# GNN layers on one core: more picked tiles in the later layers, node rows split behind the node network, layer 0's parameters set early

## The chip, the cores and the metric

One NeuronCore of a Trainium2 chip runs the whole kernel. The metric is the device time of one execution in microseconds, given as the median of several runs. A profile is one further execution, recorded by the hardware profiler.

## What is computed

A graph with N = 5000 nodes, E = 165000 edges sorted by target, and rows of 64 floats. After a layer norm and an encoder, four convolutions run, then a last convolution of another kind. One convolution, with `ea` the encoded edge attributes:

```
m = relu(x[src] + ea) + EPS
logits = m * t
mx = segment_max(logits, dst);  e = exp(logits - mx[dst])
denom = segment_sum(e, dst)
agg = segment_sum(m * e / denom[dst], dst)
h = agg + x
h = relu(layernorm(h @ W1 + b1));  out = h @ W2 + b2
```

Layers 1 to 3 take `h = relu(layernorm(x))` in and add their result to `x`. The last part is `x + segment_sum(feat[dst] * weight, src)`.

## The kernel before

**Windows.** The edges lie in two halves (partitions 0 to 63 and 64 to 127, one partition per feature). A window holds 1536 edges of each half, as 12 columns of 128. A layer has 52 full windows, worked off in a loop of 26 pairs, and 4 half windows behind it. All five engines run their own program and wait for each other by semaphores; the order on each engine is that of the code.

**One window.** GpSimd gathers the source rows of the node table `h_tab`: 24 indirect DMAs of 128 rows into `xg` (line 813). TensorE's `forward` (lines 850 to 892) turns them into PSUM (`zl`, line 888). In layer 0 it first turns the raw edge attributes (862), ScalarE copies them (`at`, 1007), TensorE encodes them (869), ScalarE copies the result (1010), which is also stored as `feat`; later layers load `feat` and ScalarE puts it into `zl` (1027). ScalarE's `logits` then makes `keep` (1013), three pieces of `u` (1016) and `zl` in SBUF (1020). VectorE's `window` (1138 to 1163) copies the next index list first (`next_lists`, 1136; it releases the gathers of the window after the next), then runs two scans for the segment maximum (1143, 1144), a step and a copy to `wmax` (1147, 1148), the difference (1149), for which ScalarE takes the exponential (1042, 1043), and two scans for the sums `den` and `num` (1155, 1159), each followed by a copy of its last column to `carry` (1162, 1163). TensorE's `back` (906 to 920) turns the sums (918), ScalarE empties them (`st_all`, 1035), SyncE stores them. On TensorE the loop's order is `forward` of the next window, `back` of this one, `select` of the one after the next (lines 929 to 934). Rows gathered or picked in one period are used in the next.

**Picked tiles.** Of a window's 24 columns some need no gather. For each a one-hot tile `hot[n]` (125 x 40 x 128, fp8, 625 KB) says which node each edge takes, and `select` (894 to 904) multiplies its 40 pieces with `hb`, the node rows as three bf16 parts: 40 matmuls and 40 weight loads per tile. ScalarE copies the result (`hx`, 1051) and `forward` adds it (880). VectorE makes a tile once (`make_hot`, 1165 to 1176; the comparison is line 1174), behind the window's work, in layer `MADE_IN[n]`; SyncE stores it in `hot_tab` (`keep_hot`, 717) and loads it in later layers (`load_hot`, 709) as soon as TensorE has done with the tile of the window before. `HOT` says how many tiles each layer picks.

```
HOT = [0, 2, 2, 2]
MADE_IN = [0, 0]
```

**Between layers** lies the node network: 10 chunks of 4 tiles, handed between TensorE, ScalarE and VectorE (VectorE's part from line 1284). In layers 0 to 2 ScalarE also makes the first bf16 part of each chunk's rows (1116) and VectorE the other two (1310 to 1312), among the chunks.

**Start.** VectorE prepares the run lists (1208 to 1223), clears `x_acc` (1233), adds the bias to `xin` (1235), and sets the layer's parameters, `tcur` last (1241 to 1254).

## Time and profile before

| | |
|---|---|
| median of 3 runs | 12004.82 us (11995.02 to 12009.29) |
| profiled execution | 12019.62 us, its span 12017.9 us |
| mean granted clock of TensorE | 0.693 of full speed |
| busy: TensorE, VectorE, ScalarE, GpSimd | 49%, 55%, 27%, 54% |
| loop of layer 0, of layers 1 to 3 (first to last index copy) | 202.2 to 2555.5; 2837.5 to 4984.7, 5248.7 to 7396.6, 7660.7 to 9804.3 us |
| last part begins | about 9984 us |

In rows of a timeline the first number is the start in us from the beginning of the span, the second the time of the instruction or of a run of equal ones (the last number is then how many), PE is TensorE, DVE VectorE, ACT ScalarE, POOL GpSimd, SP SyncE. A bracket gives the idle time of that engine just before and what ended it; "issue" stands for a wait that ends at no event in the profile, "remote" for one whose releaser the profile does not know. Ends of matmuls are modelled.

### The profile page before, as it was taken

To read this page: it belongs to the slowest core of one execution; us is meant where nothing else is said; L and a number is where in the kernel's file an instruction comes from. 1 tells how busy PE (TensorE), PEld (TensorE's weight loads), DVE (VectorE), ACT (ScalarE), POOL (GpSimd) and SP (SyncE) were. 2 spreads that over 40 slices of the span, in tenths; PEclk is the share of its full clock that TensorE was granted. 3 is DMA by queue.
4 is the path that set the end of the run, shared out by engine and by line. 5 is a ranking of instruction groups with operands and counts; after the bars stand their busy time and mean duration, and the time that the engine had idled before them with its cause. 6 is when DMAs were issued, how large, how long until landed. Compare 5 with 4: busy or idle time off the path is not lost. (4 is left out here: it accounts for less than half of the span.)

```text
span 12017.9 us, 108305 instructions
## 1 busy us (share of the span) xinstructions
PE 5831.7 (49%) x31762; PEld 4084.9 (34%) x31762; DVE 6593.7 (55%) x8324; ACT 3300.0 (27%) x4956; POOL 6511.6 (54%) x6157
## 2 busy tenths in 40 slices
PE   2333333344444444444444444444444447888887
PEld 1222222233333333333333333333333334444443
DVE  5666666664444444444444445444444456899887
ACT  1232323333223222333332223322333232111110
POOL 5545454444444444444444444444444445888887
PEclk6666666666666666666666666666666667999998
DMA  5434343432333333323333333233333334555554
GB/s 141 129 122 133 122 133 124 131 128 81 118 118 116 118 116 116 111 80 116 117 116 116 118 117 116 77 115 116 117 117 116 115 120 86 100 94 102 98 96 85
DMA packets 839892, 1354.59 MB, mean 113 GB/s; under 512 B 499870, under 2 KB 555900, under 8 KB 838154
## 3 DMA queue, kind: packets, MB, share of 16 engines
q1 hardware_dynamic: 523256, 1135.94, 27.0%
q0 software_dynamic: 312640, 214.30, 11.9%
q10 hardware_dynamic: 3916, 3.40, 0.1%
q8 instruction: 36, 0.59, 0.0%
q14 instruction: 44, 0.36, 0.0%
HBM read 806.66 MB, written 546.46 MB: 113 GB/s over the span
## 5 line engine op out<-in xcount | busy, mean ns | idle before, releaser
L813 POOL DMA_INDIRECT xg<-h_tab,idx x4656 | 4457.5, 957 | 4584.3 <-DVE idx L1136 3084.3
L902 PE MATMUL turn<-hb,hot 125*128 125x192 bf16 x12480 | 1852.4, 294 | 3030.4 <-issue 2969.0
L902 PEld LDWEIGHTS turn<-hb,hot 125*128 125x128 fp8e4 x12480 | 1309.8, 114 | 3563.5 <-issue 3523.1
L1136 DVE COPY idx<-idx_full 128x24 int32 x208 | 37.1, 178 | 4356.0 <-ACT zl L1020 4355.7
L1482 POOL DMA_INDIRECT acc<-vm,tgt x1026 | 1601.7, 1561 | 342.0 <-issue 286.6
L1051 ACT ACTIVATE hx<-turn 128x384 bf16<-128x384 f32 x156 | 76.5, 490 | 3744.7 <-PE turn L902 3563.1
L918 PE MATMUL turn<-ident,den 128*128 128x128 f32 x2592 | 487.5, 332 | 934.0 <-ACT st_all L1035 867.7
L1035 ACT ACTIVATE st_all<-turn 128x512 f32<-128x512 f32 (+1 forms) x1344 | 747.7, 576 | 395.4 <-PE turn L918 298.4
L1555 PE MATMUL zl<-spreadz,lo_hot 128*128 128x512 f32 x1620 | 775.6, 616 | 93.1 <-DVE spreadz L1731 93.1
L869 PE MATMUL zl<-at,attrW 128*128 128x512 f32 x336 | 314.9, 1049 | 1014.8 <-ACT at L1007 888.8
L1731 DVE TENSOR_TENSOR spreadz<-turn,hi_hot 128x2560 f32<-128x2560 f32 x270 | 762.7, 2825 | 54.9 <-ACT gh L1616 12.8
L1143 DVE TENSOR_TENSOR_SCAN rx<-rp,carry,zl 128x1536 f32<-128x1536 bf16 (+1 forms) x224 | 739.7, 3302 | 27.9 <-ACT zl L1020 15.5
L1155 DVE TENSOR_TENSOR_SCAN den<-keep,start,rx 128x1536 f32<-128x1536 bf16 (+1 forms) x224 | 739.1, 3300 | 28.5 <-issue 3.9
L1159 DVE TENSOR_TENSOR_SCAN num<-keep,start,rx 128x1536 f32<-128x1536 bf16 (+1 forms) x224 | 739.0, 3299 | 7.9
L1144 DVE TENSOR_TENSOR_SCAN segmax<-rp,rx 128x1536 f32<-128x1536 bf16 (+1 forms) x224 | 725.6, 3239 | 7.6
L918 PEld LDWEIGHTS turn<-ident,den 128*128 128x128 f32 x2592 | 389.4, 221 | 986.3 <-ACT st_all L1035 912.3
L1016 ACT ACTIVATE u<-zl,attrB 128x512 f32<-128x512 f32 (+1 forms) x672 | 647.7, 1102 | 58.2 <-remote 49.2
L918 PE MATMUL turn<-ident,num 128*128 128x128 f32 x2592 | 603.5, 409 | 40.8 <-issue 17.5
L1174 DVE TENSOR_TENSOR hot<-rx,hot_src 128x5120 fp8e4<-128x5120 f32 x104 | 566.2, 5487 | 16.4 <-issue 15.8
L918 PEld LDWEIGHTS turn<-ident,num 128*128 128x128 f32 x2592 | 489.4, 223 | 118.6 <-ACT st_all L1035 67.4
L888 PE MATMUL zl<-ident,xg 128*128 128x128 f32 x2436 | 460.8, 342 | 132.3 <-issue 93.3
L1555 PE MATMUL rx<-spreadz,lo_hot 128*128 128x512 f32 x1080 | 507.5, 592 | 0.0
(275 smaller groups left out, 8137.5 us busy)
## 6 DMA issues: line engine op xcount, KB each, us to landing
sums<-st_all SPq DMA_DIRECT2D x208, 1536.0 KB
hot<-hot_tab SPq DMA_DIRECT2D x312, 625.0 KB
ea<-feat SPq DMA_DIRECT2D x158, 768.0 KB
srcB<-src_flat SPq DMA_DIRECT2D x108, 768.0 KB
rp<-run_pen SPq DMA_DIRECT2D x210, 384.2 KB
xg<-h_tab,idx POOLq DMA_INDIRECT x4656
hot_tab<-hot SPq DMA_DIRECT2D x104, 625.0 KB
run_head<-zeros SPq DMA_DIRECT2D x216, 192.0 KB
```

Of the source, the lines that this page charges most:

```text
L813: g_.indirect_dma_start(xg[b][:, k, h, :], None, h_tab[:, :], bass.IndirectOffsetOnAxis(ap=idx[b][:, h, k:k + 1] if small is None else idx ...
L902: ins = pe.matmul(picked[:, :, n % 2, :], hot[n][0:PN, t_, :], hb[0:PN, t_, :, :], start=t_ == 0, stop=t_ == NT - 1, skip_group_check=True)
L918: ins = pe.transpose(ps[6 + (b + r) % 2][:, j * P:(j + 1) * P], sum_v[:, gr * gt + j, :], ident[:, :])
L1016: a.activation(u[b][:, 0:width].rearrange("c (p k) -> c k p", k=NG * gt)[:, gr * gt:(gr + 1) * gt, :], ps[gr][:, 0:gt * P].rearrange("c (k ...
L1035: a.activation(st[b].rearrange("p h k c -> p k h c")[:, gr * gt:(gr + 1) * gt, :, s_ * D:(s_ + 1) * D], ps[6 + (b + r) % 2][:, 0:gt * P].r ...
L1143: link(v.tensor_tensor_scan(rx[:, 0:width], rp[b][:, 0:width], zl[:, 0:width], carry[:, 0:1], ALU.min, ALU.max))
L1144: v.tensor_tensor_scan(segmax[:, 0:width][:, ::-1], rp[b][:, 1:width + 1][:, ::-1], rx[:, 0:width][:, ::-1], -BIG, ALU.min, ALU.max).then_ ...
L1155: v.tensor_tensor_scan(den[b][:, 0:width], keep[b][:, 0:width], rx[:, 0:width], start2[:, 0:1], ALU.mult, ALU.add).then_inc(den_ok, 1)
L1159: v.tensor_tensor_scan(num[b][:, 0:width], keep[b][:, 0:width], rx[:, 0:width], start2[:, 1:2], ALU.mult, ALU.add).then_inc(sums_ok, 1)
L1482: g_.indirect_dma_start(acc[i][:, :], bass.IndirectOffsetOnAxis(ap=tgt[b][:, t_:t_ + 1], axis=0), vm[b][:, t_, :], None, compute_op=ALU.ad ...
L1555: ins = pe.matmul(bank[:, :], lo_hot[b][:, n, :], z[:, part * 512:(part + 1) * 512], start=False, stop=True, skip_group_check=True)
L1731: v.tensor_tensor(spreadz[(XT * b + n) % 2][:, :, :], rows_bank[2][:, at_:at_ + D].unsqueeze(1).broadcast_to([P, NT, D]), hi_hot[b][:, n, ...
```

## The change

1. `HOT` becomes `[0, 2, 3, 4]` and `MADE_IN` `[0, 0, 1, 2]`: a third picked tile in layers 2 and 3, made in layer 1, and a fourth in layer 3, made in layer 2. The room for both is that of `at`, which only layer 0 uses. The semaphores of the tiles become one for loads and one for stores: `select` waits for all tiles of its window before the first.
2. In layer 0 `window` copies the next index list behind the difference; in the other layers it stays first. The copy to `wmax` goes behind the difference in all layers.
3. `den` and `num` share one buffer, and one copy takes both last columns to `carry`.
4. The rows are split into three parts behind the network, in two pieces of 24 and 16 tiles: ScalarE copies a piece and makes its first part, VectorE the other two.
5. Layer 0's parameters and `tcur` are set ahead of the run lists. Clearing `x_acc` is dropped; adding the bias to `xin`, and setting `x_acc`, go to the start of layer 0's node network.

```diff
-HOT = [0, 2, 2, 2]
-MADE_IN = [0, 0]
+HOT = [0, 2, 3, 4]
+MADE_IN = [0, 0, 1, 2]
...
-            at = [sb(f"at{i}", [P, NG, GC], F32, c) for i in range(2)]
+            with ExitStack() as first_layer:
+                at = [sb(f"at{i}", [P, NG, GC], F32, first_layer) for i in range(2)]
+            hot_later = [sb(f"hot{n}", [P, NT, P], F8, c) for n in range(2, 4)]
+            src_later = [[sb(f"hot_src{n}_{i}", [P, P], F32, c) for i in range(2)] for n in range(2, 4)]
...
-            den = [sb(f"den{i}", [P, W], F32, c) for i in range(2)]
-            num = [sb(f"num{i}", [P, W], F32, c) for i in range(2)]
+            sums2 = [sb(f"sums2_{i}", [P, 2, W], F32, c) for i in range(2)]
+            den, num = ([x[:, n, :] for x in sums2] for n in range(2))
...
+            SPLIT = [l + 1 < L and HOT[l + 1] > 0 for l in range(L)]
+            SPLIT_ROOMS = [(rx.rearrange("p (t d) -> p t d", d=D), slice(0, W // D)),
+                           (turn.rearrange("p (t d) -> p t d", d=D), slice(W // D, NT))]
...
-            def hot_uses(l, n, w):
-                return FULLW * sum(HOT[m] > n for m in range(l)) + w
+            def out_count(l, w):
+                return 16 + 16 * (FULLW * sum(len(made(m)) for m in range(l)) + len(made(l)) * w)
+
+            def in_count(l, w):
+                return 16 * (FULLW * sum(HOT[0:l]) + HOT[l] * (w + 1))
...
                     def load_hot(l, w):
                         for n in range(HOT[l]):
-                            if isinstance(w, int) and w == 0:
-                                sp.wait_ge(hot_out[n], 16 * FULLW + 16)
+                            if isinstance(w, int) and w == 0 and n == 0:
+                                sp.wait_ge(hot_out, out_count(l, 0))
                             if not (isinstance(w, int) and w == 0):
                                 sp.wait_ge(hot_ps, ps_count(l, w - 1, n))
-                            sp.dma_start(hot_words[n][0:PN, :], hot_tab[n][w]).then_inc(hot_in[n], 16)
+                            sp.dma_start(hot_words[n][0:PN, :], hot_tab[n][w]).then_inc(hot_in, 16)
...
                     def select(g, w, l, b):
                         for n in range(HOT[l]):
-                            pe.wait_ge(hot_in[n], 16 * hot_uses(l, n, w) + 16)
+                            if n == 0:
+                                pe.wait_ge(hot_in, in_count(l, w))
+                                pe.sem_inc(load_go, 1)
...
-                                a.activation(hb[:, cs, 0, :], h_cur[:, cs, :], ACT.Relu)
                                 a.activation(h_cur[:, cs, :], h_cur[:, cs, :], ACT.Relu).then_inc(h_ok, 1)
+                        if SPLIT[l]:
+                            a.wait_ge(h_ok, base + MC)
+                            for bank, ts_ in SPLIT_ROOMS:
+                                a.activation(bank, h_cur[:, ts_, :], ACT.Copy)
+                                a.activation(hb[:, ts_, 0, :], h_cur[:, ts_, :], ACT.Copy).then_inc(split_ok, 1)
...
-                        if width == W:
+                        if width == W and l:
                             next_lists(w + 2, b)
                         link(v.tensor_tensor_scan(rx[:, 0:width], rp[b][:, 0:width], zl[:, 0:width], carry[:, 0:1], ALU.min, ALU.max))
                         v.tensor_tensor_scan(segmax[:, 0:width][:, ::-1], rp[b][:, 1:width + 1][:, ::-1], rx[:, 0:width][:, ::-1], -BIG,
                                              ALU.min, ALU.max).then_inc(max_ok, 1)
                         v.wait_ge(max_ok, g + 1 + M0)
                         v.tensor_scalar(step[:, :], segmax[:, 0:1], carry[:, 0:1], 0.0, ALU.subtract, ALU.max)
+                        v.tensor_tensor(rx[:, 0:width], segmax[:, 0:width], zl[:, 0:width], ALU.subtract).then_inc(diff_ok, 1)
+                        if width == W and not l:
+                            next_lists(w + 2, b)
                         v.tensor_copy(wmax[:, w:w + 1] if isinstance(w, int) else wmax[:, bass.ds(w, 1)], segmax[:, 0:1])
-                        v.tensor_tensor(rx[:, 0:width], segmax[:, 0:width], zl[:, 0:width], ALU.subtract).then_inc(diff_ok, 1)
                         v.wait_ge(diff_ok, g + 1 + D0)
                         link(v.tensor_copy(carry[:, 0:1], segmax[:, width - 1:width]))
...
-                        link(v.tensor_copy(carry[:, 1:2], den[b][:, width - 1:width]))
-                        link(v.tensor_copy(carry[:, 2:3], num[b][:, width - 1:width]))
+                        link(v.tensor_copy(carry[:, 1:3], sums2[b][:, :, width - 1]))
...
                     def make_hot(g, w, i, l, b):
                         link = Chain(v, list_step, LIST_STEPS + MADE_BEFORE[l] + w)
                         if made(l):
                             v.wait_ge(out_lists, 16 * 6)
+                            if l:
+                                for half in range(2):
+                                    v.wait_ge(feat_out[half], 16 * PAIRS + FT0)
+                                    v.sem_inc(gather_go, 1)
                             link(v.tensor_copy(rx[:, 0:NT], code[:, :]))
+                            v.wait_ge(hot_src_in[b], src_count(l, i))
+                            v.sem_inc(gather_go, 1)
+                            v.wait_ge(hot_out, out_count(l, w))
+                            v.sem_inc(gather_go, 1)
                         for n in made(l):
-                            v.wait_ge(hot_src_in[b], src_count(l, i))
-                            v.wait_ge(hot_out[n], 16 * w + 16)
-                            v.sem_inc(gather_go, 1)
                             v.tensor_tensor(hot[n][:, :, :], rx[:, 0:NT].unsqueeze(2).broadcast_to([P, NT, P]),
                                             hot_srcB[n][b].unsqueeze(1).broadcast_to([P, NT, P]), ALU.is_equal, saturate=False
...
+                    def begin(l):
+                        link = layer_links[l]
+                        v.memset(carry[:, 0:1], -BIG)
+                        v.memset(carry[:, 1:4], 0.0)
+                        v.tensor_copy(W1c[:, :], W1s[:, bass.ds(l, 1), :].rearrange("k l m -> k (l m)"))
+                        v.tensor_copy(W2c[:, :], W2s[:, bass.ds(l, 1), :].rearrange("k l m -> k (l m)"))
+                        v.wait_ge(ha_ok, MC * l + 1)
+                        v.tensor_copy(ncur[:, 0:1, :], nGs[:, bass.ds(l, 1), :])
+                        v.tensor_copy(ncur[:, 1:2, :], nBs[:, bass.ds(l, 1), :])
+                        v.tensor_copy(lncur[:, 0:1], lnGs[:, bass.ds(l, 1)])
+                        v.tensor_copy(lncur[:, 1:2], lnBs[:, bass.ds(l, 1)])
+
+                        link(v.tensor_copy(tcur[:, 0:1], ts[:, bass.ds(l, 1)]))
+                        v.tensor_scalar(tcur[:, 1:2], tcur[:, 0:1], EPS, None, ALU.mult).then_inc(tcur_ok, 1)
+
+                    def add_bias(l):
+                        v.tensor_tensor(x_acc[:, :, :], x_acc[:, :, :], b2s[:, bass.ds(l, 1), :].broadcast_to([P, NT, D]),
+                                        ALU.add)
+
+                    begin(0)
...
-                    v.memset(x_acc[:, :, :], 0.0)
-                    v.wait_ge(fx_in, 16)
-                    v.tensor_tensor(xin[:, :, :], xin[:, :, :], linbs.unsqueeze(1).broadcast_to([P, NT, D]), ALU.add
-                                    ).then_inc(lin_ok, 1)
-                    v.wait_ge(lin_ok, 1)
...
+                        if l:
+                            begin(l)
+                            add_bias(l)
+                        link = layer_links[l]
...
+                        if not l:
+                            v.wait_ge(fx_in, 16)
+                            v.tensor_tensor(xin[:, :, :], xin[:, :, :], linbs.unsqueeze(1).broadcast_to([P, NT, D]), ALU.add
+                                            ).then_inc(lin_ok, 1)
+                            v.tensor_copy(x_acc[:, :, :], b2s[:, 0:1, :].broadcast_to([P, NT, D])).then_inc(lin_ok, 1)
+                            v.wait_ge(lin_ok, 2)
+                        for k in range(MC + 3):
...
-                            if k > 3 and SPLIT[l]:
-                                cs = slice((k - 4) * MT, (k - 3) * MT)
-                                v.wait_ge(h_ok, base + k - 3)
-                                link(v.tensor_tensor(h_rest[:, :, :], h_cur[:, cs, :], hb[:, cs, 0, :], ALU.subtract))
-                                link(v.tensor_copy(hb[:, cs, 1, :], h_rest[:, :, :]))
-                                v.tensor_tensor(hb[:, cs, 2, :], h_rest[:, :, :], hb[:, cs, 1, :], ALU.subtract).then_inc(hb_ok, 1)
-                            if 2 < k < MC + 3:
+                            if k > 2:
...
+                        for n, (bank, ts_) in enumerate(SPLIT_ROOMS if SPLIT[l] else []):
+                            v.wait_ge(split_ok, 2 * l + n + 1)
+                            link(v.tensor_tensor(bank, bank, hb[:, ts_, 0, :], ALU.subtract))
+                            link(v.tensor_copy(hb[:, ts_, 1, :], bank))
+                            v.tensor_tensor(hb[:, ts_, 2, :], bank, hb[:, ts_, 1, :], ALU.subtract).then_inc(hb_ok, 1)
```

The order on two engines, from the built programs.

TensorE in the loop of layer 3, from the end of one `select` to the end of the next (turn is the PSUM bank that `select` and `back` write; ISA and REGISTER_ALU are waits and counters). Before:

```order
L918 MATMUL turn<-ident,den 128x128 x8
L915 REGISTER_ALU
L918 MATMUL turn<-ident,den 128x128 x4
L914 REGISTER_ALU
L915 REGISTER_ALU
L918 MATMUL turn<-ident,num 128x128 x4
L915 REGISTER_ALU
L918 MATMUL turn<-ident,num 128x128 x4
L915 REGISTER_ALU
L918 MATMUL turn<-ident,num 128x128 x4
L896 ISA
L898 REGISTER_ALU
L902 MATMUL turn<-hb,hot 128x3x64 x80
```

After:

```order
L928 MATMUL turn<-ident,sums_0 128x128 x8
L925 REGISTER_ALU
L928 MATMUL turn<-ident,sums_0 128x128 x4
L924 REGISTER_ALU
L925 REGISTER_ALU
L928 MATMUL turn<-ident,sums_0 128x128 x4
L925 REGISTER_ALU
L928 MATMUL turn<-ident,sums_0 128x128 x4
L925 REGISTER_ALU
L928 MATMUL turn<-ident,sums_0 128x128 x4
L905 ISA
L908 REGISTER_ALU
L912 MATMUL turn<-hb,hot 128x3x64 x80
L908 REGISTER_ALU
L912 MATMUL turn<-hb,hot 128x3x64 x80
```

The select has 160 matmuls instead of 80, in two rounds of two tiles with a counter between, behind the same transposes; 12 matmuls take its rows instead of 6, and the last group of gathered columns has 2 instead of 3.

VectorE in a window of layer 0, around the index copy. Before:

```order
L1136 COPY idx<-idx_full 128x24
L1143 SCALAR_TENSOR_TENSOR rx<-rp,carry,zl 128x1536
L85 ISA
L1144 SCALAR_TENSOR_TENSOR segmax<-rp,rx 128x1536
L1147 TENSOR_SCALAR step<-segmax,carry 128x1
L1148 ISA
L1148 COPY wmax<-segmax 128x1
L1149 TENSOR_TENSOR rx<-segmax,zl 128x1536
L1151 COPY carry<-segmax 128x1
```

After:

```order
L1157 SCALAR_TENSOR_TENSOR rx<-rp,carry,zl 128x1536
L85 ISA
L1158 SCALAR_TENSOR_TENSOR segmax<-rp,rx 128x1536
L1161 TENSOR_SCALAR step<-segmax,carry 128x1
L1162 TENSOR_TENSOR rx<-segmax,zl 128x1536
L1150 ISA
L1150 COPY idx<-idx_full 128x24
L1165 ISA
L1165 COPY wmax<-segmax 128x1
L1167 COPY carry<-segmax 128x1
```

The index copy and the copy to wmax stand behind the two scans, the step and the difference.

## Rows read from the trace of the kernel before

**Rows 1.** The page: costliest groups of instructions (columns as the page explains: busy, mean | idle before).

```profile
L902 PE MATMUL turn<-hb,hot 125*128 125x192 bf16 x12480 | 1852.4, 294 | 3030.4 <-issue 2969.0
```

**Rows 2.** Timeline of ScalarE, two windows of layer 2.

```profile
6000.03 0.49 ACT L1051 ACTIVATE hx<-turn 128x384 bf16<-128x384 f32 x1 [24.14 <-PE turn L902]
...
6042.33 0.49 ACT L1051 ACTIVATE hx<-turn 128x384 bf16<-128x384 f32 x1 [23.92 <-PE turn L902]
```

**Rows 3.** Timeline of GpSimd in the first of them: first and last of 22 gathers.

```profile
6007.77 0.95 POOL L813 DMA_INDIRECT xg<-h_tab,idx  x1 [15.13 <-DVE idx L1136]
...
6034.20 0.95 POOL L813 DMA_INDIRECT xg<-h_tab,idx  x1 [0.30 <-issue]
```

**Rows 4.** Timeline of VectorE there: the index copy.

```profile
6006.60 0.18 DVE L1136 COPY idx<-idx_full 128x24 int32 x1 [22.60 <-ACT zl L1020]
```

**Rows 5.** Timeline of TensorE there: selects of two windows.

```profile
6010.73 5.32 PE L902 MATMUL turn<-hb,hot 125*128 125x192 bf16 x48
...
6033.63 0.32 PE L902 MATMUL turn<-hb,hot 125*128 125x192 bf16 x1 [1.78 <-issue]
...
6039.23 3.06 PE L902 MATMUL turn<-hb,hot 125*128 125x192 bf16 x18 [0.36 <-issue]
...
6081.56 3.36 PE L902 MATMUL turn<-hb,hot 125*128 125x192 bf16 x20 [0.35 <-issue]
```

**Rows 6.** Timeline of TensorE at the end of layer 1, behind 12 gathers.

```profile
4972.69 5.43 PE L902 MATMUL turn<-hb,hot 125*128 125x192 bf16 x47 [0.52 <-issue]
```

**Rows 7.** Stretches: length, busy time of each engine, granted clock, DMA share, GB/s.

```profile
6000.00:6006.00 6.00, 2.65 (x25) 2.20 (x23) 0.00 (x0) 5.93 (x6) 0.00 (x0) 1.00 0.32 132
4972.69:4978.00 5.31, 5.31 (x48) 5.17 (x49) 5.28 (x3) 0.00 (x0) 0.00 (x0) 0.73 0.63 205
```

**Rows 8.** Timelines of VectorE, ScalarE and GpSimd in one window of layer 0.

```profile
1033.77 0.18 DVE L1136 COPY idx<-idx_full 128x24 int32 x1 [14.78 <-ACT zl L1020]
...
1040.89 1.75 DVE L1149 TENSOR_TENSOR rx<-segmax,zl 128x1536 f32<-128x1536 f32 x1
...
1054.35 10.89 DVE L1174 TENSOR_TENSOR hot<-rx,hot_src 128x5120 fp8e4<-128x5120 f32 x2 [0.38 <-issue]
1080.42 0.18 DVE L1136 COPY idx<-idx_full 128x24 int32 x1 [15.18 <-ACT zl L1020]
...
1069.28 1.08 ACT L1007 ACTIVATE at<-turn 128x512 f32<-128x512 f32 x2 [21.45 <-remote]
...
1061.34 0.96 POOL L813 DMA_INDIRECT xg<-h_tab,idx  x1 [0.30 <-issue]
...
1063.86 0.95 POOL L813 DMA_INDIRECT xg<-h_tab,idx  x1 [0.30 <-issue]
```

**Rows 9.** Timeline of ScalarE in the first window of layer 0.

```profile
200.35 1.64 ACT L1020 ACTIVATE zl<-u,tcur 128x1536 f32<-128x1536 f32 x1
...
225.30 0.60 ACT L1010 ACTIVATE at<-zl 128x512 f32<-128x512 f32 x1 [4.35 <-remote]
...
240.70 1.63 ACT L1020 ACTIVATE zl<-u,tcur 128x1536 f32<-128x1536 f32 x1
```

**Rows 10.** Timelines of ScalarE and VectorE at the start.

```profile
189.17 1.08 ACT L1007 ACTIVATE at<-turn 128x512 f32<-128x512 f32 x2 [97.92 <-DVE tcur L1254]
...
169.35 1.75 DVE L1223 SCALAR_TENSOR_TENSOR hi_t<-x_acc,hi_t 108x1536 f32<-108x1536 f32 x1
...
202.17 0.18 DVE L1136 COPY idx<-idx_full 128x24 int32 x1 [13.03 <-ACT zl L1020]
```

**Rows 11.** Stretches, as in rows 7: node networks of layers 0 and 3.

```profile
2652.60:2764.70 112.10, 63.99 (x368) 56.76 (x368) 61.01 (x149) 48.16 (x222) 38.49 (x40) 0.68 0.20 63
9883.00:9984.00 101.00, 60.21 (x368) 53.03 (x368) 51.52 (x122) 47.72 (x221) 38.45 (x40) 0.70 0.22 69
```

**Rows 12.** Timelines of TensorE and VectorE at the start of layer 1.

```profile
2773.02 7.63 PE L902 MATMUL turn<-hb,hot 125*128 125x192 bf16 x65 [15.68 <-DMA hot<-hot_tab]
...
2837.54 0.18 DVE L1136 COPY idx<-idx_full 128x24 int32 x1 [68.03 <-ACT zl L1020]
```

More of the change, by code:

```diff
@@ L534, in gnn @@
             src_t = node_room[0:ROWS, 0:W]
-            hot_cols = sb("hot_cols", [ROWS, max(1, *ROUNDS), P], F32, c)
+            hot_cols = sqjunk.rearrange("p t d -> p (t d)").bitcast(F32).rearrange("p (r e) -> p r e", e=P)[0:ROWS, 0:max(ROUNDS), :]
             with ExitStack() as lists_room:
@@ L542, in gnn @@
             hb = sb("hb", [P, NT, 3, D], BF16, c)
-            hot = [sb(f"hot{n}", [P, NT, P], F8, c) for n in range(NHOT)]
+            hot = [sb(f"hot{n}", [P, NT, P], F8, c) for n in range(2)] + hot_later
             hot_words = [x.rearrange("p t e -> p (t e)").bitcast(I32) for x in hot]
-            hot_srcB = [[sb(f"hot_src{n}_{i}", [P, P], F32, c) for i in range(2)] for n in range(NHOT)]
+            hot_srcB = [[sb(f"hot_src{n}_{i}", [P, P], F32, c) for i in range(2)] for n in range(2)] + src_later
             hx = [sb(f"hx{i}", [P, max(1, *ROUNDS), 3, 2, D], BF16, c) for i in range(2)]
-            h_rest = sb("h_rest", [P, MT, D], F32, c)
             off_t = x_acc.rearrange("p t d -> p (t d)")[0:ROWS, 0:W]
@@ L573, in gnn @@
             hot_src_in = [sem(f"hot_src_in{i}") for i in range(2)]
-            hot_out, hot_in = ([sem(f"{name}{n}") for n in range(NHOT)] for name in ("hot_out", "hot_in"))
+            hot_out, hot_in, split_ok = sem("hot_out"), sem("hot_in"), sem("split_ok")
             LAST_LISTS = sum(E - h * HALF - FULLW * W - s * W // 2 > 0 for s in range(LAST) for h in range(2))
@@ L724, in _ @@
                     sp.sem_inc(tab_out, 16)
-                    for n in range(NHOT):
-                        sp.sem_inc(hot_out[n], 16)
+                    sp.sem_inc(hot_out, 16)
                     load(0, 0, 0, True)
@@ L924, in layer @@
                         if HOT[l]:
-                            pe.wait_ge(hb_ok, MC * l)
+                            pe.wait_ge(hb_ok, 2 * l)
                         select(g0, 0, l, 0)
@@ L1132, in _ @@
                     v.sem_inc(diff_ok, D0)
-                    STEPS = 6
+                    STEPS = 5
                     def next_lists(w, b):
@@ L1197, in _ @@
                     v.memset(hinT[D:D + 1, :], 1.0)
+                    PER_LAYER = [9 + MC * 4 + (4 if SPLIT[l] else 0) for l in range(L)]
+                    layer_links = [Chain(v, node_step, sum(PER_LAYER[0:l])) for l in range(L)]
+                    def begin(l):
[15 more added lines that the diff above has]
+                    begin(0)
                     def by_edge(t):
@@ L1229, in _ @@
                     assert link.n == LIST_STEPS, link.n
-                    SPLIT = [l + 1 < L and HOT[l + 1] > 0 for l in range(L)]
-                    PER_LAYER = [9 + MC * (6 if SPLIT[l] else 4) for l in range(L)]
                     v.wait_ge(pads_ok, 5)
-                    v.memset(x_acc[:, :, :], 0.0)
-                    v.wait_ge(fx_in, 16)
-                    v.tensor_tensor(xin[:, :, :], xin[:, :, :], linbs.unsqueeze(1).broadcast_to([P, NT, D]), ALU.add
-                                    ).then_inc(lin_ok, 1)
-                    v.wait_ge(lin_ok, 1)
                     v.wait_ge(idx_full_in, 16 * 6)
                     for l in range(L):
-                        link = Chain(v, node_step, sum(PER_LAYER[0:l]))
-                        v.memset(carry[:, 0:1], -BIG)
-                        v.memset(carry[:, 1:4], 0.0)
-                        v.tensor_copy(W1c[:, :], W1s[:, bass.ds(l, 1), :].rearrange("k l m -> k (l m)"))
-                        v.tensor_copy(W2c[:, :], W2s[:, bass.ds(l, 1), :].rearrange("k l m -> k (l m)"))
-                        v.wait_ge(ha_ok, MC * l + 1)
-                        v.tensor_copy(ncur[:, 0:1, :], nGs[:, bass.ds(l, 1), :])
-                        v.tensor_copy(ncur[:, 1:2, :], nBs[:, bass.ds(l, 1), :])
-                        v.tensor_copy(lncur[:, 0:1], lnGs[:, bass.ds(l, 1)])
-                        v.tensor_copy(lncur[:, 1:2], lnBs[:, bass.ds(l, 1)])
-                        v.tensor_tensor(x_acc[:, :, :], x_acc[:, :, :], b2s[:, bass.ds(l, 1), :].broadcast_to([P, NT, D]),
-                                        ALU.add)
-                        link(v.tensor_copy(tcur[:, 0:1], ts[:, bass.ds(l, 1)]))
-                        v.tensor_scalar(tcur[:, 1:2], tcur[:, 0:1], EPS, None, ALU.mult).then_inc(tcur_ok, 1)
+                        if l:
+                            begin(l)
+                            add_bias(l)
+                        link = layer_links[l]
                         with v.Fori(0, FULL_PAIRS) as i:
@@ L1284, in _ @@
                         v.wait_ge(out_lists, 16 * 6)
-                        for k in range(MC + 4 if SPLIT[l] else MC + 3):
+                        if not l:
[5 more added lines that the diff above has]
+                        for k in range(MC + 3):
                             if k < MC:
@@ L1767, in _ @@
                                     rx[:, 0:1024].rearrange("p (t d) -> p t d", d=D), ALU.add).then_inc(lin_ok, 1)
-                    v.wait_ge(lin_ok, 2)
+                    v.wait_ge(lin_ok, 3)
                     for n in range(ACCS):
```

4 lines of the change are left out of this document (2 added, 2 removed).

## Prediction

> **What bounds the kernel now.** I read the page first, for its costliest groups with the idle time ahead of them, then the timeline of one window of layer 2 engine by engine, then the same for layer 0, for the start and for the stretch between two layers. On the page the reader is to see that TensorE is idle for 3030.4 us ahead of its 12480 select matmuls, and that nearly all of it is put down to "issue": it waited for no event that the profile shows [rows 1].
>
> One period of layer 2 runs from one copy of the picked rows (hx) to the next, 6000.03 to 6042.33, 42.30 us [rows 2]. It falls into four pieces. ScalarE does hx, keep, u and zl, VectorE then copies the next index list, and GpSimd starts its first gather at 6007.77: 7.74 us [rows 2 to 4]. Its 22 gathers follow at an even pitch, the last starting at 6034.20: 26.43 us, so 26.43/21 = 1.26 us each [rows 3]. TensorE is the interesting one: of the window's 80 select matmuls 48 run in 5.32 us, then single ones follow 1 to 3 us apart, 14 in all, and only from 6039.23, 5.03 us after the last gather was started, do the last 18 run in 3.06 us [rows 5]. The next hx follows 3.10 us after that start. 7.74 + 26.43 + 5.03 + 3.10 = 42.30. The following window closes with 20 in 3.36 us [rows 5]. So TensorE all but stands still while gathers are under way, and whatever it has not got through before then is added to the end of the period. The rows gathered in a period are used a period later; the gathers are on the path only through this standstill.
>
> Layer 0 picks nothing and shows the same thing at another place: ScalarE's second copy of turned edge attributes starts 21.45 us late, at 1069.28, 5.42 us after the last of 24 gathers [rows 8]. VectorE's period there is 1033.77 to 1080.42, 46.65 us [rows 8].
>
> The profiled execution took 12019.62 us, 14.8 us over the median of 12004.82; sums are made against the former and brought down by 14.8 at the end. About 0.2% (24 us) is what a measurement can tell from no change.
>
> **The change, part by part.**
> *Third and fourth tile.* Layer 2 loses one gather per window and layer 3 two: -1.26 and -2.52 us. TensorE gains 40 and 80 matmuls. They stand at the end of the select, so if 62 or 60 of a window's matmuls come ahead of the closing run, as now, the closing run grows from 18 to 20 matmuls to 58 to 60 in layer 2 and 98 to 100 in layer 3. What such a run costs the trace shows twice: 47 in 5.43 us where only half as many gathers held it up [rows 6], 65 in 7.63 us at a layer's start [rows 12]; 0.116 and 0.117 us each. I take 0.10 us for matmuls beyond 47, because the clock, 0.73 in the mean over those 47 [rows 7], is still on its way up, with ends of 0.117 and 0.08 (0.08 scales 0.116 by 0.73). Layer 2: 5.43 + 12 x 0.10 = 6.6 us instead of about 3.2, less 1.26, +2.1 us a window. Layer 3: 5.43 + 52 x 0.10 = 10.6, less 3.2 and 2.52, +4.9. Times 50 loop windows: +105 and +245, **+350 us**, with ends of about +300 and +410. The further hot loads (625 KB, 132 GB/s [rows 7], so 4.7 us each) cost nothing: each is released when its tile's matmuls of the window before are done, which the longer closing run staggers, so the last one still starts at the end of the run, as now. If they all started there instead, the third and fourth would come 4.7 and 9.5 us later, and would meet the gathers; I keep half of the first in the range. The extra copy of hx and its matmuls lie beside ScalarE's keep.
>
> *Making the tiles.* VectorE makes one more tile per window in layers 1 and 2. One takes 10.89/2 = 5.45 us [rows 8], and VectorE idles 22.60 us in such a window [rows 4], so 0 us, 5.45 x 50 = 272 us per layer if that cover were gone. GpSimd's gathers keep their pitch, 1061.34 to 1063.86 in two steps, while VectorE makes tiles from 1054.35 for 10.89 us [rows 8]. The Trainium skill ("SBUF — State Buffer", "SBUF: two separate sides") says that the port pair of VectorE and GpSimd is an exclusive lock, and warns that descriptors for GpSimd's transfers can starve under a VectorE instruction. By that rule the 100 makings would hold up the gathers, some +545 us; the unchanged pitch speaks against it (the time would be 12860). SyncE gets one more store and one column load per window and waits for the new tile ahead of its next loads; those loads are used a window later, so I take +5 us for all, with ends 0 and +50.
>
> *Layer 0's index copy* moves from ahead of the first scan to behind the difference at 1040.89, which takes 1.75 us: the copy comes at 1042.6 instead of 1033.77, and the gathers 8.9 us later in the window [rows 8]. Before them, TensorE and ScalarE get 8.9 us more without gathers. This can go three ways. The kernel's first window of layer 0, whose attributes had been turned ahead of its gathers, needs 240.70 - 200.35 = 40.35 us from zl to zl [rows 9], 6.3 less than 46.65. If on the contrary ScalarE's later copies still wait for the gathers' end, that end is 8.9 us later and what remains after it perhaps 2 us shorter: +7. Between them the transposes of the sums, which now meet no gathers at a window's end, take the room that the forward part gains. I take 0, with -6.3 and +7 as the ends; these are rivals below.
>
> *Layer 0's parameters first.* ScalarE's first copy of layer 0 waits 97.92 us for tcur, until 189.17, and the first window begins at 202.17, 13.0 us later [rows 10]. VectorE's list work ends at 169.35 + 1.75 = 171.1 [rows 10], so the earliest start is some 175 (-27). Gathers of the first windows may hold TensorE up there as they do later, which could cost most of the 13 us that follow the first copy (-14). I take **-20**. The adds on xin and x_acc, 2.8 us each, reappear at the start of layer 0's node network: +3 (0 to +6).
>
> *Rows split behind the network.* With the split among the chunks the network takes 112.10 us, in layer 3, which has none, 101.00 [rows 11]: -11 in each of three layers, **-33 us**. The split itself, about 10 us of copies and subtractions, then lies beside the loads of the first tiles, for which TensorE waits 15.68 us [rows 12], and beside the back-to-back gathers, behind which VectorE idles 68.03 us [rows 12]. Without that cover it would give back 10 of the 11. The merged carry copy and the order of wmax are hidden: VectorE idles 22.60 us behind them [rows 4].
>
> *Layer prologues:* 2 and 4 gathers fewer, 80 and 160 matmuls more: +3 in all.
>
> Sum: +350 + 5 + 0 - 20 + 3 - 33 + 3 = +308; 12019.6 + 308 - 14.8 = 12313, say **12315 us**. With the ends of the tiles and one microsecond either way in layer 0 the forecast's own range is 12200 to 12440.
>
> **Rivals.**
> *B, layer 0 runs ahead.* As its first window: -6.3 x 51 = -321, 11995 us. For it: there ScalarE's copies got through one by one while gathers ran, with waits of 4.35 us and the like [rows 9]. Against: no sums were being turned or stored yet.
> *C, faster: the added matmuls find room.* If the singles in the standstill, or the time ahead of it, take them all, the tiles bring only their gathers: -1.26 x 50 - 2.52 x 50 = -189 instead of +350, 11775 us. It decides once the closing run stays at 20. Against: 62 and 60 of 80 come before the closing run in the two windows shown, and the time ahead of the standstill does not grow.
> *D, layer 0 waits for later gathers:* +7 x 51 = +357, 12670 us. For it: the 21.45 us wait ends with the gathers, wherever they lie.
> *B and C together:* 11455.
> *The parts that should help do nothing* (xin late, the split uncovered): +50 on any of these; small.
>
> **How the numbers follow.** Forecast 0.38, B 0.24, C 0.13, D 0.17, B and C 0.05, anything else (the port rule among it) 0.03. The range from 11760 to 12600 takes in forecast, B and C whole and the nearer half of D, and leaves out some 0.17. Faster by over 0.2%: C, B with C, and nearly half of B (0.11), with 0.01 of the rest: 0.30. Within 0.2%: 0.05 of B and 0.01 of the forecast: 0.06. Slower: 0.64.
>
> **What would show it.** In layer 2 a select with 47 or 48 quick matmuls, a dozen singles, a closing run of 58 to 60 near 6.6 us and a period near 44.4; in layer 3 a run near 100 in 10.6 us and 47.2. In layers 0 and 1 periods of 46.6 and 42.4. First window near 182; networks near 101 us. The forecast is wrong if the closing run is not longer, if the standstill itself ends sooner than 5 us after the gathers, or if layer 0's period leaves 46.6 by more than a microsecond.

## The result, and the profile after

The changed kernel takes 12257.19 us (median of 8 runs, 12240.57 to 12279.81) against 12004.73 us (8 runs): ratio 1.0213, 95% interval 1.0202 to 1.0224, so 2.1% slower. Its profiled execution has a span of 12288.3 us, 270.4 more than the kernel before.

The page of the kernel after, costliest groups, with [rows 1] for comparison:

```profile
L912 PE MATMUL turn<-hb,hot 125*128 125x192 bf16 x18720 | 2368.1, 283 | 3011.7 <-issue 2883.8
```

There are half again as many select matmuls (18720 against 12480), and the idle time ahead of them has hardly changed (3011.7 us against 3030.4).

Stretches of the kernel after, from the first to the last zl of each layer (columns as in [rows 7]):

```profile
168.80:2544.00 2375.20, 850.25 (x4754) 605.21 (x4754) 1535.91 (x816) 769.63 (x1040) 1197.89 (x1254) 0.62 0.39 133
2737.20:4960.80 2223.60, 947.09 (x6247) 742.71 (x6247) 1259.91 (x760) 678.15 (x816) 1095.73 (x1148) 0.66 0.39 132
5150.30:7476.00 2325.70, 1121.99 (x8491) 910.73 (x8491) 1259.81 (x760) 694.77 (x868) 1047.97 (x1098) 0.70 0.41 139
7666.70:10134.30 2467.60, 1325.68 (x10582) 1105.11 (x10582) 963.82 (x656) 703.80 (x868) 1000.08 (x1048) 0.69 0.38 129
```

The same stretches of the kernel before:

```profile
200.40:2638.30 2437.90, 898.68 (x4754) 615.97 (x4754) 1548.55 (x868) 754.68 (x1040) 1190.98 (x1248) 0.62 0.40 128
2835.70:5048.60 2212.90, 964.36 (x6229) 740.06 (x6226) 970.98 (x710) 679.07 (x817) 1095.56 (x1148) 0.65 0.35 116
5246.90:7459.90 2213.00, 961.73 (x6230) 737.53 (x6227) 971.19 (x710) 678.72 (x816) 1095.53 (x1148) 0.66 0.35 116
7658.90:9867.70 2208.80, 966.12 (x6228) 740.71 (x6225) 971.19 (x710) 678.65 (x816) 1095.64 (x1148) 0.65 0.35 116
```

These rows say where the time went: layer 3 +258.8, layer 2 +112.7, layer 1 +10.7, layer 0 -62.7. The first zl comes 31.6 us earlier, and the three stretches between the layers are shorter by 4.2, 8.8 and 8.3. The last part is longer by 3.8, which no step of the change explains. All of it makes +270.4.

One window of layer 2 in the kernel after, timelines of TensorE, GpSimd and ScalarE, for [rows 2, 3, 5]:

```profile
6002.85 5.08 PE L912 MATMUL turn<-hb,hot 125*128 125x192 bf16 x46
...
6028.49 0.32 PE L912 MATMUL turn<-hb,hot 125*128 125x192 bf16 x1 [1.79 <-issue]
6029.89 8.35 PE L912 MATMUL turn<-hb,hot 125*128 125x192 bf16 x64 [1.08 <-issue]
...
5999.88 0.95 POOL L821 DMA_INDIRECT xg<-h_tab,idx  x1 [18.34 <-DVE idx L1150]
...
6025.06 0.95 POOL L821 DMA_INDIRECT xg<-h_tab,idx  x1 [0.30 <-issue]
...
5996.91 1.63 ACT L1030 ACTIVATE zl<-u,tcur 128x1536 f32<-128x1536 f32 x1
...
6038.27 0.33 ACT L1061 ACTIVATE hx<-turn 128x192 bf16<-128x192 f32 x1 [3.86 <-PE turn L912]
...
6042.90 1.63 ACT L1030 ACTIVATE zl<-u,tcur 128x1536 f32<-128x1536 f32 x1
```

46 matmuls start quickly and 10 singles follow. TensorE runs on at 6029.89, 4.83 us after the last of 21 gathers started, and then has 64 left, which take 8.35 us where 18 to 20 took 3.1 to 3.4. This closing run is one of the longest: over the windows of the loop it has 60 to 66 matmuls and takes 7.0 us in the mean, where the kernel before needs 3.4. ScalarE's second copy of hx waits for their end, and everything else follows as before. From zl to zl this window takes 45.99 us; the mean over the loop is 44.45 us against 42.12 before.

In layer 3 (TensorE and ScalarE, kernel after) the closing run shown has 100 matmuls, and its period from zl to zl is 47.77 us; over the loop the run has 99 to 105 matmuls and takes 11.0 us in the mean:

```profile
8644.71 11.22 PE L912 MATMUL turn<-hb,hot 125*128 125x192 bf16 x100 [0.38 <-issue]
...
8613.09 1.63 ACT L1030 ACTIVATE zl<-u,tcur 128x1536 f32<-128x1536 f32 x1
...
8660.86 1.63 ACT L1030 ACTIVATE zl<-u,tcur 128x1536 f32<-128x1536 f32 x1
```

Layer 0 no longer has one period but mostly two kinds in turn, with some windows between them. ScalarE and GpSimd of the kernel after:

```profile
1155.94 1.63 ACT L1030 ACTIVATE zl<-u,tcur 128x1536 f32<-128x1536 f32 x1
...
1184.15 1.63 ACT L1030 ACTIVATE zl<-u,tcur 128x1536 f32<-128x1536 f32 x1
...
1236.52 1.08 ACT L1017 ACTIVATE at<-turn 128x512 f32<-128x512 f32 x2 [26.39 <-remote]
...
1245.53 1.64 ACT L1030 ACTIVATE zl<-u,tcur 128x1536 f32<-128x1536 f32 x1
...
1167.38 0.95 POOL L821 DMA_INDIRECT xg<-h_tab,idx  x1 [14.77 <-DVE idx L1150]
...
1202.30 0.95 POOL L821 DMA_INDIRECT xg<-h_tab,idx  x1 [4.99 <-DVE idx L1150]
```

28.2 us from zl to zl where the forward part got through ahead of the gathers, then 61.4 us where ScalarE's copies waited 26.39 us for the end of a run of gathers that had hardly a gap in it (4.99 us). Over the first 51 periods the mean is 44.6 us, before 46.0.

The network of layer 1 in the kernel after, and the start (ScalarE's first copy, VectorE's first scan), for [rows 10, 11]:

```profile
4975.80:5077.40 101.60, 59.88 (x368) 52.56 (x368) 51.38 (x122) 44.67 (x211) 38.59 (x40) 0.70 0.22 69
```

```profile
157.81 0.60 ACT L1017 ACTIVATE at<-turn 128x512 f32<-128x512 f32 x1 [65.77 <-remote]
...
172.83 3.42 DVE L1157 TENSOR_TENSOR_SCAN rx<-rp,carry,zl 128x1536 f32<-128x1536 bf16 x1 [0.25 <-DVE hi_t L1267]
```

Without the split the network takes 101.6 us. At the start ScalarE no longer waits for tcur, and VectorE goes from its lists to the first scan with 0.25 us between.

### The profile page after: what moved, and what is told of

The parts are those of the page before. It is cut to its first block and busy times, and to the rows that moved or that the text cites. A ratio compares the mean times of both kernels' runs of the same rounds, so it can differ in the third digit from the quotient of the medians.

```text
span 12288.3 us, 123584 instructions
## 1 busy us (share of the span) xinstructions
PE 6264.0 (51%) x38470; PEld 4602.0 (37%) x38470; DVE 7136.4 (58%) x8236; ACT 3357.7 (27%) x5032; POOL 6371.5 (52%) x6001
## 5 line engine op out<-in xcount | busy, mean ns | idle before, releaser
L821 POOL DMA_INDIRECT xg<-h_tab,idx x4500 | 4312.1, 958 | 4976.3 <-DVE idx L1150 3527.6
L912 PE MATMUL turn<-hb,hot 125*128 125x192 bf16 x18720 | 2368.1, 283 | 3011.7 <-issue 2883.8
L912 PEld LDWEIGHTS turn<-hb,hot 125*128 125x128 fp8e4 x18720 | 1890.5, 112 | 3497.0 <-issue 3445.8
L928 PE MATMUL turn<-ident,sums 128*128 128x128 f32 x5184 | 1081.1, 377 | 1512.5 <-ACT st_all L1045 1109.2
L928 PEld LDWEIGHTS turn<-ident,sums 128*128 128x128 f32 x5184 | 881.2, 222 | 1663.8 <-ACT st_all L1045 1211.1
L1194 DVE TENSOR_TENSOR hot<-rx,hot_src 128x5120 fp8e4<-128x5120 f32 x208 | 1137.4, 5489 | 352.9 <-issue 258.8
L1171 DVE TENSOR_TENSOR_SCAN sums<-keep,start,rx 128x1536 f32<-128x1536 bf16 (+1 forms) x224 | 739.1, 3300 | 30.0 <-DVE start L1169 0.2
L1175 DVE TENSOR_TENSOR_SCAN sums<-keep,start,rx 128x1536 f32<-128x1536 bf16 (+1 forms) x224 | 739.0, 3299 | 7.8
L896 PE MATMUL zl<-ident,xg 128*128 128x128 f32 (+1 forms) x2436 | 397.2, 303 | 114.2 <-issue 62.7
L1586 PEld LDWEIGHTS zl<-spreadz,lo_hot 128*128 128x128 f32 x1620 | 295.3, 196 | 407.1 <-issue 269.5
L870 PE MATMUL turn<-ident,ea 128*64 128x128 f32 x2592 | 257.8, 376 | 248.7 <-ACT at L1017 136.4
```

The costliest lines, as they stand in the source:

```text
L821: g_.indirect_dma_start(xg[b][:, k, h, :], None, h_tab[:, :], bass.IndirectOffsetOnAxis(ap=idx[b][:, h, k:k + 1] if small is None else idx ...
L912: ins = pe.matmul(picked[:, :, n % 2, :], hot[n][0:PN, t_, :], hb[0:PN, t_, :, :], start=t_ == 0, stop=t_ == NT - 1, skip_group_check=True)
L928: ins = pe.transpose(ps[6 + (b + r) % 2][:, j * P:(j + 1) * P], sum_v[:, gr * gt + j, :], ident[:, :])
L1171: v.tensor_tensor_scan(den[b][:, 0:width], keep[b][:, 0:width], rx[:, 0:width], start2[:, 0:1], ALU.mult, ALU.add).then_inc(den_ok, 1)
L1175: v.tensor_tensor_scan(num[b][:, 0:width], keep[b][:, 0:width], rx[:, 0:width], start2[:, 1:2], ALU.mult, ALU.add).then_inc(sums_ok, 1)
L1194: v.tensor_tensor(hot[n][:, :, :], rx[:, 0:NT].unsqueeze(2).broadcast_to([P, NT, P]), hot_srcB[n][b].unsqueeze(1).broadcast_to([P, NT, P]) ...
```

## The experiments

The theory (S): while gathers are under way TensorE all but stands still, so what a select has not started by then follows as a closing run, some 5 us after the last gather; a further tile adds 40 matmuls to it and takes away one gather of 1.26 us. Rivals: that other parts of the change cost the time (M), that a tile's load and making cost it (L), that stores and loads hold TensorE up (T), that the number of gathers decides (G). Kernels ran on several chips, on which the kernel before itself takes 11869 to 12006 us; each is set against its own runs of it.

**Two tiles, all else kept.**

```diff
-HOT = [0, 2, 3, 4]
-MADE_IN = [0, 0, 1, 2]
+HOT = [0, 2, 2, 2]
+MADE_IN = [0, 0]
```

> The change without its further picked tiles: two in layers 1 to 3 as before, all its other parts kept. Theory S (TensorE stands still while gathers run, so further tiles lengthen the closing run of a select): the windows of layers 2 and 3 go back from 44.5 and 47.1 us to 42.1, layer 1 from 42.4 to 42.1, about -113, -259 and -11 us, total near 11875, faster than the kernel before. Rival M (the other parts, a split behind the network or the late index copy, cost part of the time): total above 11950.

11848.12 us against 12006.38, ratio 0.9866 (0.9849 to 0.9882). Windows of layers 1 to 3 take 41.9 to 42.0 us again, the loops 2204, 2200 and 2207 us (before 2213, 2213 and 2209). The rest of the change is worth 1.3%; all of the loss is the tiles. M falls.

**One tile.**

```diff
-HOT = [0, 2, 2, 2]
-MADE_IN = [0, 0]
+HOT = [0, 1, 1, 1]
+MADE_IN = [0]
```

> As the two-tile kernel, but with one picked tile in layers 1 to 3, so 23 gathers a window and 40 select matmuls. Theory S: 40 matmuls fit into the 46 to 48 that run before the standstill, the closing run of 3.1 us goes, one gather of 1.26 us comes: period near 40.5 instead of 42.1, -1.6 x 150 = -240, total near 11635. Rival G (the number of gathers decides, which is what speaks for picking tiles): +1.26 x 150 = +190, total near 12065.

11746.07 us, ratio 0.9782 (0.9766 to 0.9799). Layers 1 to 3 run at 40.7 us a window, as S has it and with one gather more; G falls. The total missed by 111 us, for two reasons. Layer 0 took 2524 us instead of 2383. And the loops of layers 1 to 3 became shorter by 179 us and not by 240, because each begins with a window of some 68 us where the two-tile kernel needs 31 to 33. The shorter stretches between the layers (some 31 us each) gave back only part of it. TensorE, GpSimd and ScalarE of this kernel in layer 2:

```profile
6036.10 3.96 PE L912 MATMUL turn<-hb,hot 125*128 125x192 bf16 x40
6043.87 1.88 PE L896 MATMUL zl<-ident,xg 128*128 128x128 f32 x8 [3.80 <-issue]
...
6060.90 0.96 POOL L821 DMA_INDIRECT xg<-h_tab,idx  x1 [0.31 <-issue]
...
6066.10 0.33 ACT L1061 ACTIVATE hx<-turn 128x192 bf16<-128x192 f32 x1 [22.38 <-remote]
```

There is no closing run left: all 40 had started and by the modelled ends were done at 6040.06, and at 6043.87 TensorE went on to matmuls of the next forward part, which stand behind them. Yet hx, which waits for nothing but the 40, started 26 us after their modelled end, 5.20 us after the last gather. So it is not only later matmuls that come late beside gathers, it is also the signal of matmuls that the records show as done.

**The matmuls without a load.** Two tiles, the second one's matmuls issued twice.

```diff
-                            for t_ in range(NT):
+                            for t_ in list(range(NT)) * (1 + n % 2):
```

> As the two-tile kernel, but the second tile's 40 matmuls are issued twice over, the second time from a fresh start, with no further load, gather or making. Theory S: the closing run grows from 19 to about 59 matmuls, +4.2 to +5 us a window, period near 46.7, +690 over three layers, total near 12565. Rival L (what costs in a further tile is its load of 625 KB and its making, not its matmuls): within 30 us of the two-tile kernel.

12466.27 us (one run, before 12006.38). The windows take 45.8 us, +3.9 on the two-tile kernel. TensorE at the end of a select:

```profile
6008.81 6.42 PE L912 MATMUL turn<-hb,hot 125*128 125x192 bf16 x59 [0.38 <-issue]
```

59 matmuls, a little quicker than expected. 3.9 less the 1.26 us of a gather is 2.6; the real third tile cost 44.45 - 41.9 = 2.5. Nothing is left for its load. L falls for the loads.

**The making.** Two tiles used, a third made and stored in layer 1 (the lists of its columns widened to match).

```diff
-MADE_IN = [0, 0]
+MADE_IN = [0, 0, 1]
```

> Two picked tiles in layers 1 to 3, and the third tile made and stored in layer 1 but never loaded. If making it is free beside VectorE's idle time: layer 1's loop as in the two-tile kernel, 2204 us from first to last zl. If making and storing it is what lengthened layer 1 in the change (2224 us): 2224, total near 11868, layers 2 and 3 unchanged at 41.9 a window.

Layer 1 took 2185.5 us where layers 2 and 3 of the same run took 2167.0 and 2170.4: the making costs some 17 us a layer, 0.3 us a window of its 5.45, on a chip on which these loops are 1.6% shorter than on the first (kernel 11717.43 us, before 11869.32, one run each). The trace shows where it appears: layer 1's closing run has 18.9 matmuls in the mean and takes 3.2 us, those of layers 2 and 3 have 15.5 and 15.8 and take 2.7, while the run of gathers and the 4.4 us behind its last one are the same in all three. (The first window and the half windows of the layer give part of the 0.5 us back.)

**Fewer gathers.** Two tiles; in layers 1 to 3 the first four columns of a window are not gathered, so those edges get old rows. (The counts that TensorE waits for are lowered to match; that part of the edit is left out here.)

```diff
-                                if is_hot(l, k, h, gt):
+                                if is_hot(l, k, h, gt) or (l and small is None and k < GT):
```

> As the two-tile kernel, but 8 of the 22 gathers of a full window (its first four columns, both halves) are left out in layers 1 to 3, so those edges get old rows and the output is not the reference's. Theory S: TensorE's standstill ends 5 us after the last of 14 gathers, so the period falls by 8 x 1.26 = 10.1 us, from 42.0 to 31.9, and the closing run keeps its 18 to 20 matmuls or loses a few to a shorter standstill; total near 11850 - 1510 = 10340. Rival T (the stores and hot loads, not the gathers, hold TensorE up): select and hx come when they come now, period above 38.

10211.51 us (one run, before 11990.04). ScalarE's zl in layer 2 of this kernel:

```profile
5015.55 1.63 ACT L1030 ACTIVATE zl<-u,tcur 128x1536 f32<-128x1536 f32 x1
...
5047.42 1.63 ACT L1030 ACTIVATE zl<-u,tcur 128x1536 f32<-128x1536 f32 x1
```

31.87 us, in the mean 31.5, with all loads and stores in place: -10.4 for 8 gathers, 1.3 us each. T falls. What the period follows is the run of gathers, with what is left to do behind it.

**The index copy.** Early again in layer 0, with two tiles and with one:

```diff
-                        if width == W and l:
+                        if width == W:
                             next_lists(w + 2, b)
...
-                        if width == W and not l:
+                        if False:
                             next_lists(w + 2, b)
```

> As the two-tile kernel, but layer 0 copies the next index list ahead of the first scan again, as the kernel before did. If the late copy is worth what layer 0's loop became shorter by in the change (2438.0 to 2375.3 us from its first to its last zl): +63, total near 11910. If layer 0 is only shorter because of its earlier start or the merged copies: 11850.

11902.32 us against 11990.04, 0.9929 (0.9912 to 0.9945); layer 0 takes 2441.7 us instead of 2382.7 (on another chip, on which the loops of layers 1 to 3 are 13 to 17 us shorter). With two tiles to make in it, layer 0 gains 59 us by the late copy.

> One picked tile and layer 0's index copy ahead of the first scan. With one tile and the late copy layer 0 took 2524 us from first to last zl, 86 more than in the kernel before. If the late copy is the reason: layer 0 near 2438, total near 11746 - 86 = 11660. If making only one tile in layer 0 is the reason: 11746.

11630.60 us, 0.9703 (0.9687 to 0.9720); layer 0 takes 2424.9 us instead of 2524.3. With one tile to make the late copy loses 99. Late in all layers, with two tiles:

```diff
-                        if width == W and l:
+                        if False:
                             next_lists(w + 2, b)
...
-                        if width == W and not l:
+                        if width == W:
                             next_lists(w + 2, b)
```

> As the two-tile kernel, but the next index list is copied behind the difference in all layers, not in layer 0 alone, so the gathers of a window start 7 to 9 us later in it. Theory S, if hx gets through before the gathers start: the select runs unhindered, periods of 33 to 40 us in part of the windows. Theory S, if hx still waits for the gathers' end: end of gathers 8.9 us later, closing run gone, period near 48, +5.8 x 150 = +870. Rival G (gathers alone bound the window): 28 + 1 us of gathers, so no more than 42.1 as now.

12117.58 us (one run, before 12006.38). Layers 1 to 3 now change between periods of 18 and 66 us, 43.7 in the mean: worse than 41.9, better than S's 48. In each layer 18 of the 51 periods are short (18 to 31 us), and in as many hx starts in the midst of the gathers; 16 take 44 to 52 us, near S's 48, and 17 take longer. My two cases were no alternatives.

**No tiles**, against the one-tile kernel with the early copy, so the index copy is early in all layers.

```diff
-HOT = [0, 1, 1, 1]
-MADE_IN = [0]
+HOT = [0, 0, 0, 0]
+MADE_IN = []
```

> No picked tiles at all, 24 gathers in every window, no tiles made, no rows split; layer 0's index copy ahead of the first scan. Theory S: hx and its wait go, so u follows the end of the standstill at once: 2.97 + 1.63 + 1.34 us to the next gather, 23 x 1.26 = 28.9 us of gathers, 5.3 us to the end of the standstill, period near 39.2 to 40.2 against 40.6 with one tile; networks near 100 us and no tiles to load; total near 11560 to 11640. Rival G: one gather more than with one tile, +1.26 x 150 = +190 on that kernel, total near 11850.

11358.71 us against 11990.04, 0.9470 (0.9454 to 0.9486), 5.3% faster than the kernel before and below what I expected. The windows come in pairs. ScalarE and GpSimd in layer 2 of this kernel:

```profile
6039.12 1.63 ACT L1030 ACTIVATE zl<-u,tcur 128x1536 f32<-128x1536 f32 x1
...
6059.42 1.15 ACT L1026 ACTIVATE u<-zl,attrB 128x512 f32<-128x512 f32 x1 [3.37 <-remote]
6060.60 1.63 ACT L1030 ACTIVATE zl<-u,tcur 128x1536 f32<-128x1536 f32 x1
...
6117.66 1.64 ACT L1030 ACTIVATE zl<-u,tcur 128x1536 f32<-128x1536 f32 x1
...
6042.08 0.95 POOL L821 DMA_INDIRECT xg<-h_tab,idx  x1 [11.66 <-DVE idx L1150]
...
6101.26 0.95 POOL L821 DMA_INDIRECT xg<-h_tab,idx  x1 [0.30 <-issue]
```

21.5 and 57.1 us: with only a forward part and some transposes to do, TensorE's signals for the next window come through during the gathers (the last piece of u waits only 3.37 us), the second window's gathers follow on the first's without a gap (48 in 59.2 us), and one standstill serves both. The mean is 39 us a window. G falls once more. The late copy was then added, first in all layers, as in the edit for two tiles, then in layer 0 alone, as the change has it:

> No picked tiles, and the next index list copied behind the difference in all layers. With no tiles and the early copy the windows of layers 1 to 3 came in pairs, 20 and 58 us, 39 us in the mean, with 48 gathers in one run of 60 us and one standstill for both. Theory S: the late copy moves the gathers of the pair 9 us back without shortening their run, so what follows the standstill is unchanged and a pair takes up to 9 us more, 39 to 43 us a window, total 11360 to 12000. Rival H (each window's forward part gets through in the 9 us ahead of its gathers, so that GpSimd's 30.2 us a window bounds the loop): 31 to 34 us a window, total near 10600.

> No picked tiles, the index copy late in layer 0 alone, as the change has it. With two tiles the late copy took 59 us off layer 0 (2382.7 against 2441.7 us from first to last zl), with one tile it added 99 (2524.3 against 2424.9), with none and late copies everywhere layer 0 took 45.0 us a window against 45.8 with early ones. If it helps here as it did with two tiles: total near 11359 - 40 = 11320. If layer 0's alternation of short and long windows depends on the stores and makings of tiles: within 100 us either way, layers 1 to 3 unchanged near 39 us a window.

Late in all layers: 11395.56 us against 11869.32 (one run each), 39.5 us a window in layers 1 to 3: no gain, and H falls. Layer 0 alone: 11230.61 against 11875.42, 0.9453 (0.9437 to 0.9469), which cannot be told from the early copy's 0.9470. All three kernels without tiles are faster than the kernel before on their own chips.

**Layer 0's parameters** behind the lists again, in the changed kernel:

```diff
-                    begin(0)
...
                     v.wait_ge(pads_ok, 5)
+                    begin(0)
```

> The change with layer 0's parameters set behind the run lists, as before; x_acc and xin stay where the change has them. Theory: the first zl, at 168.75 us in the change and 200.35 before, comes at about 188, since tcur then waits for the lists (171 us) but no longer for the adds and for xin's load (8.73 us and 5.6 us); total +19, near 12276. If the parameters alone are the gain: near 200.

12207.59 us against 11869.32 (one run each; the 12276 expected were for the first chip). The first zl comes at 184.06 us, with the parameters ahead at 168.75 (166 to 169 in all other kernels of the study). So about 15 us of the earlier start come from setting them early, and some 16 from the adds and the wait for xin that went elsewhere.

## Why the prediction held, and where its steps missed

Forecast 12315 us, measured 12257; of the profiled execution +308 was forecast and +270 came. That the sum came so near is in part luck: layer 0 and the start fell 74 us below their terms, and the other terms came out 37 us above theirs. By its terms, in us of the profiled execution:

| term | forecast | measured |
|---|---|---|
| tiles in layer 2, layer 3 | +105, +245 | +112.7, +258.8 |
| making, in layer 1 | +5 | +10.7, of which the making some 17 |
| layer 0 | 0 | -62.7 |
| start | -20 | -31.6 |
| networks, prologues, adds in layer 0 | -27 | -21.3 |
| last part | 0 | +3.8 |

*The tiles.* The mechanism was right and the size nearly so: closing runs of 60 to 66 and 99 to 105 matmuls where 58 to 60 and 98 to 100 were forecast, in 7.0 and 11.0 us in the mean instead of 6.6 and 10.6, +2.33 and +5.08 us a window instead of +2.1 and +4.9. The longer runs less the gathers saved give nearly these figures: 7.02 - 3.39 - 1.26 = 2.37 and 11.00 - 3.34 - 2.52 = 5.14. (Layer 2's +112.7 holds the making of the fourth tile too, and some -13 from the other parts, as the two-tile kernel's 2200 against 2213 shows.) Two tiles, one and none bear it out from the other side, and the repeated matmuls and the left-out gathers price its two halves. The picture behind it was too simple in one point: I counted matmuls that had started as done. The one-tile kernel shows that their signal can come 26 us later. For the sum it made no difference, since the period is set by what follows the standstill either way; it does for anyone who expects a select of 40 to be free.

*Layer 0.* The step that I put at 0 between two rivals was wrong in kind, and by the prediction's own sign: the mean period left 46.6 us by more than a microsecond, to 44.6. B and D do not exclude each other. A window that runs ahead (28 us) makes the next run of gathers follow at once, and in that one everything waits (61 us). Against the mean of 46.0 before, that is -1.4 us a window, and the sign depends on what else the layer does (-59 us with two tiles to make, +99 with one).

*Making.* I put VectorE's 5.45 us at nothing and SyncE's work at +5; it came to some 17 us a layer, 0.3 a window. GpSimd's pitch stayed at 1.26 us (in the kernel after 1.259 in the mean, within the makings and outside them), so the makings do not hold up the gathers, which would have cost 272 a layer. What grew is the closing run, by some three matmuls; which of the added instructions does it was not separated. The section that the prediction cites from the Trainium skill ("SBUF — State Buffer", "SBUF: two separate sides") ties the starved descriptors to a VectorE instruction in a 2-port mode, and an instruction with two SBUF inputs shuts out only a GpSimd instruction that reads SBUF. The prediction left these conditions out, and no run here shows whether the makings meet them; the unchanged pitch fits a making that does not.

*Networks.* Layers 1 and 2 gave 9.7 and 11.7 us as forecast (101.6 and 100.2 us to VectorE's last step, before 111.3 and 111.9). Layer 0's gave 1.9 (109.5 against 111.4), since the two steps at its head cost more than the 3 I took: the first product on TensorE comes 20.9 us after the network's start instead of 12.9. *Start.* I let the first window wait a few microseconds behind the lists, but it followed them by 0.25.

Rival C did not come: the singles took up none of the added matmuls (9 to 15 in each select of layers 2 and 3, before 12 to 19).

## What to carry to other kernels

Before work is taken off a queue that looks busy, ask which engine waits while it runs, and count how much of the work that replaces it still has to be done after that wait: here each gather saved 1.26 us and its substitute added 3.9. A substitute that was put in earlier deserves the same test: on one and the same chip the kernel with two tiles and the early copy takes 11902 us and the one without tiles 11359, 4.6% less. And where one engine's long run holds up another, as here, moving its start can make windows alternate; judge such a change by the mean over many windows, not by one.

## What was not expected of the hardware

Signals of TensorE, not only its matmuls, are late while GpSimd's gathers run: a copy on ScalarE started 26 us after the modelled end of the only work that it waits for, 22 us after TensorE had gone on to later matmuls, and 5.2 us after the last gather. As the ends are modelled, no run here separates matmuls that end late from matmuls whose signal is late. Between VectorE and ScalarE nothing of the kind shows. In the same window of the one-tile kernel, in the midst of the gathers, ScalarE's step follows the end of VectorE's difference by 0.03 us:

```profile
6039.03 1.75 DVE L1162 TENSOR_TENSOR rx<-segmax,zl 128x1536 f32<-128x1536 f32 x1
...
6040.81 0.20 ACT L1052 ACTIVATE step<-step 128x1 f32<-128x1 f32 x1 [4.00 <-DVE rx L1162]
```

Loading of instructions is not it: the page of the one-tile kernel counts 75 packets of instructions in the whole execution, which has 208 full windows.

```profile
q8 instruction: 32, 0.52, 0.0%
q14 instruction: 43, 0.35, 0.0%
```

What in the gathers does it (their descriptors, their packets or GpSimd's own instructions) no run here separates, and no other way of gathering was tried.
